# A graph-attention kernel: the one-hots over edge targets move from VectorE to GpSimd

## The chip, the cores and the metric

The program runs on one core of one Trainium2 chip. The metric is the device time of one execution in microseconds; lower is better. Five engines work side by side, each on its own queue of instructions: TensorE (PE in the profile, with PEld for its weight loads), VectorE (DVE), ScalarE (ACT), GpSimd (POOL) and SyncE (SP, which here issues DMAs). They meet through semaphores: an instruction raises one when it is done, and another engine waits until it has reached a value.

## The reference, cut to what matters

A graph network of 3125 nodes and 50000 edges, followed by a mixture of experts. The part that the change touches is the score of each edge:

```python
xp = (x @ W).reshape(N, H, C)                        # 4 heads of 256
a_src = jnp.einsum('nhc,hc->nh', xp, att_src)
a_dst = jnp.einsum('nhc,hc->nh', xp, att_dst)
...
e = jax.nn.leaky_relu(a_src[src] + a_dst[dst], NEG_SLOPE)
m = jax.ops.segment_max(e, dst, num_segments=N)
ee = jnp.exp(e - m[dst])
```

Each edge needs two gathers of four numbers: the source's term and the target's term. The edges are sorted by target.

## The kernel before, in words

The nodes lie in 25 blocks of 125 rows. The edges are cut into 416 visits of up to 128 edges each; a visit has edges of one target block only, so a target's place within its block is a number from 0 to 124. The gathers of the edge scores are done by matrix products with one-hots. For each visit the kernel keeps two rows of 128 numbers in HBM: the low part of each edge's source (`lo_d`; the high part, one of 25, is picked later) and the local place of its target (`dloc_d`).

The edge-score stage goes over 8 chunks of 52 visits. A chunk's two rows, 6656 numbers of f16 each, are loaded to all 128 partitions by a broadcast DMA (`lo_b` and `dl_b`; two buffers, named `stage` and `one_hots` in the profile, used in turn). A one-hot is then made in place: each element is compared with the number of its partition (`is_equal` against `iota_col`). Chunk 0's rows are loaded and its one-hots made in the stage before (`build_first`).

- SyncE (`load`, L759 to L766): the loads of chunk i, first the row over sources and then that over targets. From chunk 2 on they wait until TensorE has finished chunk i-2, whose buffer they take. Both raise `s_row[p]` by 16, so a wait for 32 means both have landed.
- VectorE (`build`, L770): waits for both rows of a chunk, then makes the one-hots over sources (L772) and over targets (L773, which raises `s_oh`). The build of chunk i+1 stands in the queue four groups before the end of chunk i.
- TensorE (`body`, L846): waits for `s_oh`, then works through 13 groups of 4 visits. For a group it makes 8 products with the one-hots over sources into `s_ps` (L859) and 4 with those over targets into `d_ps` (L864); each of the two has two buffers. In chunks 0 and 1 it also makes parts of other products (`gram_part`) behind each group.
- VectorE (`body`, L776): for each group `pick` (L786) multiplies `s_ps` by the one-hots over the high part of the sources, and `total` (L796) sums the result one group later. `pick` sets an `s_ps` buffer free for TensorE.
- ScalarE (L819): copies `d_ps` out for each group.
- GpSimd has nothing to do in this stage.

Chunks 0 to 2 and 7 are written out for VectorE; 3 to 6 run in a loop of registers. After the stage come the segment maximum, the weighting of messages and the experts. In the weighting stage GpSimd issues gathers by index (L1044) and copies indices (L1039), while VectorE builds one-hots of 128x128 (L1075). In the experts GpSimd does likewise (L1371, L1693), while VectorE splits weights (L1396).

Of the kernel before, what the change touches and what calls it, by code (L numbers as in the profile page):

```python
# [35 lines left out]
ALU = mybir.AluOpType  # L36
# [62 lines left out]
def early(i, n):  # L99

    return isinstance(i, int) and i < n
# [68 lines left out]
def program(nc, x, src, dst, W, att_src, att_dst, bias, Wp, sim, temp, W1, b1, W2, b2, out):  # L170
# [14 lines left out]
    def sem(name):  # L185
        return ctx.enter_context(nc.semaphore(name))
# [9 lines left out]
    with ctx:  # L196
# [3 lines left out]
        iota_col = sbuf(ctx, "iota_col", [P, 1])  # L200
# [43 lines left out]
        s_st16, s_oh, s_hioh = sem("ed_st16"), sem("ed_oh"), sem("ed_hioh")  # L244
# [472 lines left out]
        with ExitStack() as c:  # L717
# [8 lines left out]
            v_all = psum(c, "v_ps", [P, 4, 512])  # L726
            w_ps, m_ps = v_all[:, 0:FIRST, :], v_all[:, 3, 0:KD * NX].rearrange("p (k e) -> p k e", e=NX)
            s_gr, s_ghi, s_glo, s_m = sem("gr_mm"), sem("gr_hi"), sem("gr_lo"), sem("gr_msim")
            s_grp, s_got, s_got_d, s_sel = sem("ed_grp"), sem("ed_got"), sem("ed_got_d"), sem("ed_sel")
            GR = CHUNK // 4  # L730

# [24 lines left out]
            with nc.Block() as block:  # L756
                @block.sync
                def _(sp):
                    def load(i, p):  # L759
                        if i >= 2:  # L760
                            sp.wait_ge(s_grp, GR * (i - 1))
                        for t, d in ((lo_b, lo_d), (dl_b, dloc_d)):
                            sp.dma_start(t[p], d[CHUNK * i:CHUNK * (i + 1), :].partition_broadcast(P)).then_inc(s_row[p], 16)

                    for i in range(1, 8):
                        load(i, i % 2)  # L766

                @block.vector
                def _(dve):
                    def build(i, j, p):  # L770
                        dve.wait_ge(s_row[p], 32 * (j + 1))
                        dve.tensor_scalar(lo_b[p], lo_b[p], iota_col[:, 0:1], None, ALU.is_equal)  # L772
                        dve.tensor_scalar(dl_b[p], dl_b[p], iota_col[:, 0:1], None,  # L773
                                          ALU.is_equal).then_inc(s_oh, 1)

                    def body(i, j, p):  # L776
                        for q in range(GR):
                            if q == GR - 4 and not (isinstance(i, int) and i == 7):
                                build(i + 1, j + p, 1 - p)
                            n = GR * i + q  # L780
                            b = (p + q) % 2

                            if not early(n, 2):
                                dve.wait_ge(s_got, n - 1)
                            dve.wait_ge(s_grp, n + 1)
                            dve.tensor_tensor(pick[:, b, :, :, :], s_ps[b][:, :, :].rearrange("k v (a h) -> k v h a", h=HEADS),  # L786
                                              hi_oh[:, four(n), :].unsqueeze(2).broadcast_to([P, 4, HEADS, HI]), ALU.mult).then_inc(s_sel, 1)
                            if not early(n, 1):
                                total(n - 1, 1 - b)

                    def four(n):
                        return slice(4 * n, 4 * n + 4) if isinstance(n, int) else bass.ds(4 * n, 4)

                    def total(n, b):
                        dve.wait_ge(s_sel, n + 1)
                        dve.tensor_reduce(sT[:, four(n), :], pick[:, b, :, :, :], AX.X, ALU.add).then_inc(s_got, 1)  # L796

                    dve.wait_ge(s_hioh, 8)
                    dve.memset(Msim_f[:, 2 * KD * NX:], 0.0)
                    for i in range(3):  # L800
                        body(i, i // 2, i % 2)
                    with dve.Fori(1, 3) as j:
                        body(2 * j + 1, j, 1)
                        body(2 * j + 2, j + 1, 0)
                    dve.wait_ge(s_m, 1)
                    dve.tensor_scalar(Msim[:, 0, :, :], m_ps[:, :, :], 1.0 / WS, None, ALU.mult).then_inc(s_glo, 1)
                    dve.wait_ge(s_glo, 1)
                    dve.scalar_tensor_tensor(Msim[:, 1, :, :], m_ps[:, :, :], 1.0 / WS, Msim[:, 0, :, :], ALU.mult, ALU.subtract)
                    for n in range(FIRST):
                        gram_low(dve, n, w_ps[:, n, :])  # L810
                    body(7, 3, 1)
                    total(8 * GR - 1, (8 * GR - 1) % 2)
                    dve.wait_ge(s_got_d, VISITS // 4)
                    dve.tensor_tensor(dT[:, :, :], d_p[:, :, 0, :], d_p[:, :, 1, :], ALU.add)

                @block.scalar
                def _(act):
                    def body(n, j, p):
                        act.wait_ge(s_grp, n + 1)  # L819
                        d = d_p[:, 4 * n:4 * n + 4, :, :] if isinstance(n, int) else d_p[:, bass.ds(4 * n, 4), :, :]  # L820
                        act.activation(d, d_ps[p][:, 0:16 * HEADS].rearrange("k (v n h) -> k v n h", v=4, n=2), ACT.Copy).then_inc(s_got_d, 1)  # L821
                    for n in range(2 * GR + 2):
                        body(n, n // 2, n % 2)
                    for n in range(FIRST):
                        gram_high(act, n, w_ps[:, n, :])
                    with act.Fori(GR + 1, VISITS // 8) as j:
                        body(2 * j, j, 0)
                        body(2 * j + 1, j, 1)

                @block.tensor  # L830
                def _(pe):
                    def gram_part(n):

                        if n < KD:
                            ins = product(pe, m_ps[:, n, :], Wp_p[:, :, :, n * P:(n + 1) * P], simT, range(KD), KD)
                            if n == KD - 1:
                                ins.then_inc(s_m, 1)
                        piece, k = (n - 2) // KD, (n - 2) % KD
                        if 0 <= piece < FIRST:
                            i, at, parts = PIECES[piece]  # L840
                            end = parts[-1][1]
                            ins = product(pe, w_ps[:, piece, 0:end - at], Wp_p[:, :, :, i * P:(i + 1) * P], Wp_p[:, :, :, at:end], (k,), KD)
                            if k == KD - 1:
                                ins.then_inc(s_gr, 1)

                    def body(i, j, p):  # L846
                        pe.wait_ge(s_oh, i + 1)
                        for q in range(GR):
                            n = GR * i + q
                            at_n = slice(4 * n, 4 * n + 4) if isinstance(n, int) else bass.ds(4 * n, 4)  # L850
                            _, block_of = nc.values_load_multi_w_load_instructions(
                                blocks_i[:, at_n], engines=[mybir.EngineType.PE], min_val=0, max_val=BLOCKS - 1,
                                skip_runtime_bounds_check_because="the table counts the borders at or below a visit, of which there are BLOCKS - 1")
                            if not early(n, 2):
                                pe.wait_ge(s_sel, n - 1)
                            for u in range(4):
                                for part in range(2):
                                    h0 = 2 * HEADS * part
                                    pe.matmul(s_ps[(p + q) % 2][:, u, :].rearrange("k (a h) -> k a h", h=HEADS), lo_b[p][0:ROWS, 4 * q + u, :],  # L859
                                              st16[:, :, h0:h0 + HEADS], start=(part == 0), stop=(part == 1))  # L860
                            if not early(n, 2):
                                pe.wait_ge(s_got_d, n - 1)
                            for u in range(4):
                                ins = pe.matmul(d_ps[(p + q) % 2][:, 4 * HEADS * u:4 * HEADS * (u + 1)], dl_b[p][0:ROWS, 4 * q + u, :],  # L864
                                                st16[:, bass.ds(block_of[u], 1), :].squeeze(1), start=True, stop=True)
                            ins.then_inc(s_grp, 1)
                            if early(i, 2):
                                gram_part(n)
                    steps(pe, 8, body)


# [1028 lines left out]
```

## Time and profile before

| | |
|---|---|
| median of 3 runs | 2202.01 us (2200.63 to 2206.1) |
| the profiled execution | 2200.48 us, span 2198.8 us |
| PE busy | 1905.7 us (87%) |
| DVE busy | 1500.8 us (68%) |
| ACT busy | 1132.6 us (52%) |
| POOL busy | 713.8 us (32%) |
| edge-score stage | from about 330 to about 489 us of the span |

The busy times are those of the whole program; stages differ much from each other. Time in the profile counts from the span's start. A duration in a row of one engine runs from where the engine took the instruction up to its end. A letter f16 or f32 is the type of the elements, and 128x6656 is partitions by elements.

### The profile page before, as it was taken

What the parts mean: (1) busy time and instruction counts of PE and PEld (TensorE: products, weight loads), DVE (VectorE), ACT (ScalarE), POOL (GpSimd) and SP (SyncE); (2) the same over time, 40 slices, a digit from 0 to 9 for tenths busy, and PEclk for the clock granted to TensorE, in tenths of its full rate; (3) what the DMA queues carried; (4) which work ended last, traced back from release to release, by engine and by line L of the source; (5) the groups of instructions that cost most, each with busy time, mean ns of one, the idle gap of its engine ahead of it and who ended that gap; (6) DMA issues with size and microseconds to landing.
All of it is one profiled execution on the core that took longest, in us unless ns stands there. A gap on an engine that the chain in (4) does not pass through costs nothing. (4 is left out here: it accounts for less than half of the span.)

```text
span 2198.8 us, 53326 instructions
## 1 busy us (share of the span) xinstructions
PE 1905.7 (87%) x14846; PEld 1297.1 (59%) x14847; DVE 1500.8 (68%) x4369; ACT 1132.6 (52%) x2499; POOL 713.8 (32%) x941
## 2 busy tenths in 40 slices
PE   6999977656799999999995788846999999999997
PEld 4666546553688788888885555533444454445553
DVE  7988967887677777777776999966344344443333
ACT  4444421110588788887885666645344343443332
POOL 1020000000466666666663111103333333333332
PEclk9999997557999999999998899977999999999999
DMA  7444434410699999999997777764755655645541
GB/s 279 129 147 146 147 122 188 183 66 0 231 355 358 354 362 355 345 359 356 345 361 251 216 223 221 207 220 153 252 218 174 245 204 174 238 162 170 175 159 67
DMA packets 136014, 490.15 MB, mean 223 GB/s; under 512 B 17250, under 2 KB 17458, under 8 KB 133760
## 3 DMA queue, kind: packets, MB, share of 16 engines
q0 software_dynamic: 99168, 347.42, 46.1%
q1 hardware_dynamic: 36768, 141.71, 17.9%
q8 instruction: 47, 0.77, 0.1%
q14 instruction: 31, 0.25, 0.0%
HBM read 419.17 MB, written 81.17 MB: 228 GB/s over the span
## 5 line engine op out<-in xcount | busy, mean ns | idle before, releaser
L1122 PE MATMUL main_ps<-rows,O 128*128 128x256 f16 x4992 | 573.5, 273 | 46.9 <-DVE acc L1058 28.7
L1105 ACT ACTIVATE O<-O,pk 128x128 f16<-128x128 f16 x1664 | 499.3, 387 | 119.6 <-DVE O L1075 117.6
L1122 PEld LDWEIGHTS main_ps<-rows,O 128*128 128x128 f16 x4992 | 464.1, 98 | 113.3 <-DVE acc L1058 33.8
L1044 POOL DMA_INDIRECT rows<-projected,idx x416 | 395.1, 950 | 195.3 <-issue 81.0
L1079 DVE TENSOR_SCALAR O<-O,pk 128x128 f16<-128x128 f16 x1664 | 319.5, 269 | 14.8
L1807 PE MATMUL x_h<-w_p,gram 128*128 x1344 | 303.7, 383 | 18.3 <-ACT gram L1760 9.0
L1822 PE MATMUL x_o<-w_p,gram 128*128 x1344 | 308.0, 379 | 1.4 <-ACT gram L1776 1.4
L1856 PE MATMUL pj_ps<-gram,xsT 128*125 128x512 f16 x1200 | 271.6, 385 | 7.3 <-ACT xsT L402 4.1
L1807 PEld LDWEIGHTS x_h<-w_p,gram 128*128 128x128 f16 x1344 | 130.9, 99 | 168.5 <-issue 26.9
L1856 PEld LDWEIGHTS pj_ps<-gram,xsT 128*125 128x125 f16 x1200 | 163.1, 139 | 103.5 <-ACT xsT L402 6.9
L1822 PEld LDWEIGHTS x_o<-w_p,gram 128*128 128x128 f16 x1344 | 129.2, 98 | 147.1 <-issue 1.6
L1768 ACT ACTIVATE h_g<-h_b 128x512 f32<-128x512 f32 x56 | 35.3, 630 | 303.2 <-DVE h_b L1740 303.2
L1730 DVE SCALAR_TENSOR_TENSOR x_o<-x_o,b_t 128x1024 f32<-128x1024 f32 x56 | 69.0, 1232 | 162.0 <-PE x_o L1822 118.1
L1705 POOL DMA_INDIRECT out_dram<-x_y,xi x56 | 57.5, 1027 | 352.0 <-DVE x_y L1733 352.0
L1865 PE MATMUL n_pj<-gram,PK 128*128 128x512 f16 (+3 forms) x900 | 153.8, 330 | 1.9 <-ACT PK L1318 1.9
L1075 DVE TENSOR_SCALAR O<-iota,pk 128x128 f16<-128x128 f16 x416 | 113.0, 272 | 58.7 <-PE small_ps L1127 29.1
L1760 ACT ACTIVATE gram<-x_tr 128x2048 f16<-128x2048 f16 x56 | 104.8, 1871 | 50.8 <-PE x_tr L1874 50.8
L1865 PEld LDWEIGHTS n_pj<-gram,PK 128*128 128x128 f16 x900 | 83.7, 99 | 69.0 <-issue 3.5
L1740 DVE SCALAR_TENSOR_TENSOR h_b<-x_h,b_b 128x512 f32<-128x512 f32 x56 | 38.6, 690 | 105.8 <-PE x_h L1807 102.6
L1733 DVE SCALAR_TENSOR_TENSOR x_y<-x_o,gate_of_slot,x_y 128x1024 f32<-128x1024 f32 x56 | 71.9, 1284 | 43.2 <-DMA x_y<-out_dram,xi 33.5
L1039 POOL COPY idx<-srcT 128x4 int32 (+1 forms) x104 | 20.9, 201 | 244.5 <-SPq L1031 242.0
L821 ACT ACTIVATE d_p<-d_ps 128x64 f32 (+1 forms) x104 | 23.3, 224 | 142.2 <-PE d_ps L864 142.2
(348 smaller groups left out, 2524.6 us busy)
## 6 DMA issues: line engine op xcount, KB each, us to landing
w_f<-in_L_ffn_W_dram SPq DMA_DIRECT2D x14, 2048.0 KB, 13.9
b_t<-in_L_ffn_b_dram SPq DMA_DIRECT2D x56, 512.0 KB, 3.6
projected_f<-xp_f POOLq DMA_DIRECT2D x25, 500.0 KB, 3.7
projected<-xp POOLq DMA_DIRECT2D x25, 500.0 KB, 4.6
out_dram<-n_x POOLq DMA_DIRECT2D x25, 500.0 KB, 7.9
x_after_gnn_normed<-PK POOLq DMA_DIRECT2D x25, 500.0 KB, 4.4
xt<-in_x_dram SPq DMA_DIRECT2D x24, 512.0 KB, 3.3
n_own<-projected_f SPq DMA_DIRECT2D x24, 512.0 KB, 6.4
```

Source lines behind the costliest of these rows:

```text
L1044: pool.indirect_dma_start(out=rows[:, 4 * p + k, :, :].rearrange("k n d -> k (n d)"), out_offset=None, in_=xp_d[:, :], in_offset=bass.Indi ...
L1075: dve.tensor_scalar(O[:, k, 0, :], iota16[:, :], pk[:, p, k, 0:1], None, ALU.is_equal).then_inc(s_oh, 1)
L1079: ins = dve.tensor_scalar(O[:, k, 1 + h, :], O[:, k, 0, :], pk[:, p, k, 1 + h:2 + h], None, ALU.mult)
L1105: ins = act.activation(O[:, k, 1 + HEADS + h, :], O[:, k, 0, :], ACT.Copy, scale=pk[:, p, k, w:w + 1])
L1122: pe.matmul(main_ps[:, h * C:(h + 1) * C], O[:, k, 1 + HEADS * a + h, :], rows[:, 4 * p + k, b, h * C:(h + 1) * C], start=first and h % 2 ...
L1730: dve.scalar_tensor_tensor(o_ps[:, p, :], o_ps[:, p, :], 1.0 / WS, b2_t[:, p, :], ALU.mult, ALU.add).then_inc(s_ob, 1)
L1733: dve.scalar_tensor_tensor(y[:, p, :], o_ps[:, p, :], at1(gateT, i), y[:, p, :], ALU.mult, ALU.add).then_inc(s_eo, 1)
L1760: act.activation(xgT[:, p, :, :, :], tr_ps[:, :, :, :], ACT.Copy).then_inc(s_xT, 1)
L1807: ins = pe.matmul(h_ps[:, :], xgT[:, p, a, k, :], w, start=(k == 0 and a == b), stop=(k == KD - 1 and a == 1))
L1822: ins = pe.matmul(o_ps[:, p, n * 512:(n + 1) * 512], hT[:, p, a, f, :], w, start=(f == 0 and a == b), stop=(f == KF - 1 and a == 1))
L1856: ins = pe.matmul(out, lhs[:, a, k, :], rhs[:, b, k, :], start=(k == 0 and a == b), stop=(k == last - 1 and a == 1))
L1865: ins = pe.matmul(out[:, cols], lhs[:, a, k, :], rhs[:, b, k, cols], start=(k == 0 and a == b), stop=True, skip_group_check=True)
```

## The change

The one-hots over targets of chunks 1 to 7 are made by GpSimd, one operation a chunk. GpSimd waits for the same landings as VectorE and raises a semaphore of its own, `s_ohd`. VectorE's build keeps the one-hots over sources. TensorE waits for both ahead of a chunk's first group, chunk 0 excepted.

```diff
+            s_ohd = sem("ed_target_one_hots")
...
                     def build(i, j, p):
                         dve.wait_ge(s_row[p], 32 * (j + 1))
-                        dve.tensor_scalar(lo_b[p], lo_b[p], iota_col[:, 0:1], None, ALU.is_equal)
-                        dve.tensor_scalar(dl_b[p], dl_b[p], iota_col[:, 0:1], None,
-                                          ALU.is_equal).then_inc(s_oh, 1)
+                        dve.tensor_scalar(lo_b[p], lo_b[p], iota_col[:, 0:1], None, ALU.is_equal).then_inc(s_oh, 1)
...
+                @block.gpsimd
+                def _(pool):
+                    for i in range(1, 8):
+                        pool.wait_ge(s_row[i % 2], 32 * (i // 2 + 1))
+                        pool.tensor_scalar(dl_b[i % 2], dl_b[i % 2], iota_col[:, 0:1], None, ALU.is_equal).then_inc(s_ohd, 1)
...
                     def body(i, j, p):
                         pe.wait_ge(s_oh, i + 1)
+                        if not early(i, 1):
+                            pe.wait_ge(s_ohd, i)
```

## Rows read from the trace of the kernel before

**Rows 1.** Busy us by engine in one chunk's stretch, then PEclk, DMA share, GB/s.
```profile
426.00:445.00 19.00, 12.24 (x156) 11.06 (x156) 16.23 (x29) 2.70 (x13) 0.00 (x0) 0.50 0.45 179
```

**Rows 2.** Waits of the stage, 328 to 490: us in total, times, longest.
```profile
PEld s_ps L859 <- DVE pick L786: 55.1, 77, 4.1
...
DVE pick L786 <- PE d_ps L864: 9.6, 11, 1.6
```

**Rows 3.** VectorE's groups in the stage, 328 to 488: busy us, mean ns | idle.
```profile
L786 DVE TENSOR_TENSOR pick<-s_ps,PK 128x400 f32<-128x400 f32 x104 | 59.7, 574 | 22.1 <-DVE sT L796 11.1 <-PE d_ps L864 9.6
L796 DVE TENSOR_REDUCE sT<-pick 128x16 f32<-128x400 f32 (+1 forms) x103 | 57.5, 558 | 0.0
```

**Rows 4.** VectorE's timeline, builds in chunks 0 to 4: start us, duration us.
```profile
347.83 1.95 DVE L772 TENSOR_SCALAR one_hots<-one_hots,iota_col 128x6656 f16<-128x6656 f16 x1
...
366.50 1.94 DVE L772 TENSOR_SCALAR stage<-stage,iota_col 128x6656 f16<-128x6656 f16 x1
368.36 1.95 DVE L773 TENSOR_SCALAR stage<-stage,iota_col 128x6656 f16<-128x6656 f16 x1
370.22 0.57 DVE L786 TENSOR_TENSOR pick<-s_ps,PK 128x400 f32<-128x400 f32 x1
...
384.64 1.95 DVE L772 TENSOR_SCALAR one_hots<-one_hots,iota_col 128x6656 f16<-128x6656 f16 x1 [0.37 <-DMA one_hots<-dst_local_by_visit]
...
404.15 1.94 DVE L772 TENSOR_SCALAR stage<-stage,iota_col 128x6656 f16<-128x6656 f16 x1
...
424.20 1.94 DVE L772 TENSOR_SCALAR one_hots<-one_hots,iota_col 128x6656 f16<-128x6656 f16 x1
```

**Rows 5.** SyncE's timeline, loads over targets issued in chunks 0, 1, 3, 4.
```profile
330.47 0.43 SPq L763 DMA_DIRECT2D one_hots<-dst_local_by_visit  x1
...
354.49 0.43 SPq L763 DMA_DIRECT2D stage<-dst_local_by_visit  x1
...
391.43 0.43 SPq L763 DMA_DIRECT2D stage<-dst_local_by_visit  x1
...
411.11 0.43 SPq L763 DMA_DIRECT2D one_hots<-dst_local_by_visit  x1
```

**Rows 6.** The same four loads, DMA view: KB, us from issue to landing.
```profile
one_hots<-dst_local_by_visit SPq DMA_DIRECT2D x1, 1664.0 KB, 11.3
...
stage<-dst_local_by_visit SPq DMA_DIRECT2D x1, 1664.0 KB, 11.4
...
stage<-dst_local_by_visit SPq DMA_DIRECT2D x1, 1664.0 KB, 11.3
...
one_hots<-dst_local_by_visit SPq DMA_DIRECT2D x1, 1664.0 KB, 10.1
```

**Rows 7.** GpSimd's groups over the span: busy us, mean ns | idle before.
```profile
L1039 POOL COPY idx<-srcT 128x4 int32 (+1 forms) x104 | 20.9, 201 | 244.5 <-SPq L1031 242.0 <-DMA rows<-projected,idx 1.6 <-issue 0.3
...
L1716 POOL MEMSET x_y<- 128x2048 f32 x1 | 1.8, 1827 | 0.0
...
L350 POOL TENSOR_SCALAR_AFFINE_SELECT shifted<-shifted 128x130 f32<-128x130 f32 x1 | 0.3, 307 | 0.0
...
L338 POOL MEMSET unit<- 128x1 f32 x1 | 0.1, 102 | 0.0
```

**Rows 8.** Timelines of VectorE and GpSimd in the experts, 1495 to 1560.
```profile
1504.55 0.20 POOL L1693 COPY xi<-token_of_slot 128x1 int32<-128x1 int32 x1
...
1533.30 8.90 DVE L1396 SCALAR_TENSOR_TENSOR w_p<-w_f,w_p 128x2048 f16<-128x2048 f32 x4 [1.31 <-ACT w_p L1389]
...
1533.93 1.70 POOL L1693 COPY xi<-token_of_slot 128x1 int32<-128x1 int32 x1
```

**Rows 9.** L1075's durations (min/median/max ns), and both engines' timelines near 704.
```profile
L1075 DVE TENSOR_SCALAR O<-iota,pk x416: 240/254/499, 566.4 to 1182.1; 128x128 f16<-128x128 f16 x139
...
703.86 0.94 POOL L1044 DMA_INDIRECT rows<-projected,idx  x1 [0.30 <-PE small_ps L1127]
...
704.36 0.46 DVE L1075 TENSOR_SCALAR O<-iota,pk 128x128 f16<-128x128 f16 x1
```

## The prediction

> **What bounds the kernel now.** I read the views in this order: the page for the total, the busy table by stretch for the edge-score stage (about 330 to 489 us), the waits of that stage, its groups by line, and then the timeline of one chunk after another beside the loads' time to landing. Last came the few places elsewhere in the program where GpSimd and VectorE work at the same time.
>
> The edge-score stage runs on VectorE. In a stretch of one chunk it is busy 16.23 of 19 us, TensorE 12.24 at the lower of its two clock levels, and GpSimd not at all [rows 1]. What TensorE's loads wait for there is VectorE's pick, 55.1 us in 77 waits, while VectorE waits for TensorE only 9.6 us in 11 [rows 2]. A chunk is 13 groups, each a pick of 574 ns and a total of 558 ns [rows 3], and, four groups before its end, the build of the next chunk's one-hots: two operations of 128x6656, over sources and over targets. The two start 1.86 us apart, and the next pick follows 1.86 us after the second [rows 4]. So while a build runs TensorE, with two score buffers, soon stands still: a microsecond taken off VectorE here is a microsecond off the end.
>
> **What the change takes away.** VectorE loses seven target builds (chunks 1 to 7; chunk 0's is made in the stage before and stays). Seven times 1.86 us is 13.0 us, all on the path. Nothing else on VectorE changes, and the source build keeps its place and its wait.
>
> **What it adds on GpSimd.** Seven operations on 6656 f16 elements a partition, each released by the landing of both rows of its chunk. Nothing is queued behind them on GpSimd in this stage, and no DMA is issued by it. The trace has no such operation, so its length T is bounded by rows. The longest plain GpSimd operation is a memset of 2048 elements in 1827 ns [rows 7]; scaled to 6656 that is 5.94 us. An upper end is the affine select, which also reads, compares and writes: 307 ns for 130 elements [rows 7], which would be 15.7 us if all of it were per element. With a fixed part of 102 ns (the memset of one element [rows 7]) it is 10.6 us, and with the 201 ns of a copy of four elements [rows 7], which is nearly all fixed cost, 106 ns remain for 130 elements, or 0.82 ns each: 5.6 us. The copy reads and writes as the new operation does, and its answer falls beside the memset's, so I take 5.94 us and keep 5.5 to 15.7.
>
> The Trainium skill, GPSIMD Engine Reference, section 3.1, puts a light one-input body at 1.03 cycles an element; at 1.2 GHz that is an estimate of 5.7 us, and the sum below would be 1.4 us less. Section 7 of that page tells of bodies that make a truth value and then select at 2.03 cycles where the loop is not unrolled, an estimate of 11.3 us, and the sum would be about 37 us more. No run here shows either.
>
> **When it can start.** The row over targets is issued second and lands 11.3 to 11.4 us after its issue in chunks 0 to 3, and about 10 us after in the last three, of which one stands in the rows [rows 5, 6]. So GpSimd starts at 341.77 (330.47 + 11.3) for chunk 1, 365.89 for chunk 2, 402.73 for chunk 4 and 421.21 for chunk 5. For chunk 3 VectorE itself sat idle for the landing until 384.64 [rows 4].
>
> **What the two do to each other.** VectorE's source build comes 0 to 3 us after GpSimd has started: at 366.50, 384.64, 404.15 and 424.20 [rows 4]. The trace shows that such neighbours wait for each other. At 1533.93 a GpSimd copy, 0.20 us elsewhere, took 1.70 us and ended at 1535.63; VectorE was then in the first of four operations that began at 1533.30 and take 8.90 us together, so the first ends near 1535.5 [rows 8]. The other way round, an f16 operation of VectorE's that builds a one-hot, of the same kind as the builds here, has a median of 254 ns and a maximum of 499 [rows 9]; the one at 704.36 took 0.46 us and ended at 704.82, when the GpSimd operation that began at 703.86 ended (704.80) [rows 9]. I therefore let the source build wait for the whole rest of GpSimd's operation.
>
> That the longer hold is whole is more than these short rows show: they show VectorE held for some 0.25 us at a time. The Trainium skill, SBUF — State Buffer, "Who interferes with whom", says that VectorE in its fast two-port modes and GpSimd contend for one pair of ports, and that the first to issue has it for the whole instruction. By that rule the delays are those of the next paragraph; if a hold never grew beyond 0.25 us, six of them would cost 1.5 us and the time would fall by 11.5.
>
> **The sum.** End of GpSimd's operation less the old start of the source build, per chunk in which it runs:
> chunk 0: 341.77 + 5.94 = 347.71, before 347.83: no delay.
> Chunk 1: 365.89 + 5.94 = 371.83, less 366.50: 5.33.
> Chunk 2: 384.64 + 5.94 = 390.58, less 384.64: 5.94.
> Chunk 3: 402.73 + 5.94 = 408.67, less 404.15: 4.52.
> Chunk 4: 421.21 + 5.94 = 427.15, less 424.20: 2.95; chunks 5 and 6 alike, so 8.85 for three.
> Together 24.64 us of new stall on VectorE, against 13.02 saved: +11.6. Later chunks only shift, since each load is released by TensorE's progress and the distances within a chunk stay. TensorE's new wait costs nothing here: GpSimd is done before the source build is, and VectorE's build still ends last. TensorE runs at the lower clock in this stretch already [rows 1], so more idling takes nothing from it there. The profiled execution took 2200.48 us in all (span 2198.8 and 1.7 around it), 1.5 under the median of 2202.01: 2200.5 + 11.6 = 2212.1. I forecast 2212.
>
> Bounds of this case: at T = 5.5, and VectorE winning the tie in chunk 2 (both wait there for the same landing; then GpSimd ends at 384.64 + 1.95 + 5.94 = 392.5, but VectorE is not held, some 2.5 us better), 2207. At T = 8 six chunks pay 2.06 more each and chunk 0 pays 1.9: 2226. If GpSimd held the picks and totals too, VectorE would stop from the landing on: 0.6, 0, 1.4 and three times 3.0 us more, 2223.
>
> **Rivals.**
> *Held, and GpSimd slow* (T = 10.6). Six chunks pay 4.66 more, chunk 0 pays 4.54: +44, 2245; at 15.7 it is +80, 2280. For it: the comparison, and the bare affine-select row. Against it: the copy's fixed cost.
> *No hold* (the other side). The two engines overlap freely, T is 5.94, and the 13.0 us are gained, less 1 to 2 where GpSimd ends after VectorE's shorter build and TensorE wants the chunk (chunk 2: 390.58 against a build that would end at 386.5 and two groups of 1.1 us): 2189. It decides wherever the stall of a source build stays below 1.86 us on average, which with full holds would need T under 4.0 us (11.6 / 6 = 1.94 less than 5.94). Against it: rows 8 and 9. For it: no row shows a hold of VectorE longer than a quarter of a microsecond.
> *No hold, GpSimd slow* (T = 10.6). TensorE then waits for the target one-hots: landing some 11.7 us into a chunk (10.5 in the later ones) plus 10.6 is 21.1 to 22.3, against a chunk of about 17.8 (19.68 from load to load [rows 5], less 1.86). As the next load is issued by TensorE's finished groups and not by GpSimd, the lateness of 3.3 to 4.5 us returns only every other chunk, some 12 us in all: 2199, no change.
> *A partial hold*, in which GpSimd lets VectorE in between pieces of its operation: between 2194 and 2208.
>
> **How the numbers follow.** A measurement of this kernel can tell about 0.3%, or 6.6 us, from no change: faster is below 2195.4, slower above 2208.6. Held at T of 5.5 to 8: 0.47, its own range 2207 to 2226, of which 0.05 lies within 0.3%. Held and slow: 0.18. No hold: 0.20, nearly all faster. No hold and slow: 0.07. Partial: 0.08, most of it within. That makes faster 0.21, same 0.17, slower 0.62. The range reaches from the free overlap to the held case with T = 10.6: 2188 to 2246, with about 0.1 left out on either side.
>
> **What would show it.** Seven GpSimd operations of 128x6656, near 5.9 us each, that start at the landings. On VectorE one build a chunk, and in six of seven it lasts not 1.95 us but 4.9 to 7.9, ending with GpSimd's. A chunk of 21 to 23 us from load to load in the middle of the stage, against 19.7 before [rows 5], and the stage's end some 12 us later. If the builds keep 1.95 us and the chunks shrink to about 18, the hold is wrong; if TensorE's longest waits in the stage name GpSimd, T is far longer than I take it or the hold is absent. The forecast is wrong above all if the hold does not last, or if GpSimd needs other than 5.5 to 8 us.

## The result and the profile after

The changed kernel takes 2278.78 us (median of 8 runs), against 2199.99 us before (also 8 runs): a ratio of 1.0354, with a 95% interval of 1.0337 to 1.037. It is 79 us slower. The forecast was 2212 with a range of 2188 to 2246: the direction was right, the size was not.

The profiled execution has a span of 2275.7 us, 76.9 more than before. Nearly all of it arises in the edge-score stage. The operation on VectorE that ends it, the sum of the target terms (dT), starts here in the kernel before:

```profile
488.90 3.61 DVE L814 TENSOR_TENSOR dT<-d_p 128x3328 f32<-128x3328 f32 x1
```

and here in the changed kernel, 74.9 us later:

```profile
563.78 3.61 DVE L813 TENSOR_TENSOR dT<-d_p 128x3328 f32<-128x3328 f32 x1
```

GpSimd's new operations in the changed kernel's timeline (start us, duration us), all seven. Rows 7 had nothing like them:

```profile
341.20 17.12 POOL L819 TENSOR_SCALAR one_hots<-one_hots,iota_col 128x6656 f16<-128x6656 f16 x1 [18.36 <-DMA one_hots<-dst_local_by_visit]
375.48 17.09 POOL L819 TENSOR_SCALAR stage<-stage,iota_col 128x6656 f16<-128x6656 f16 x1 [17.16 <-DMA stage<-dst_local_by_visit]
408.76 18.85 POOL L819 TENSOR_SCALAR one_hots<-one_hots,iota_col 128x6656 f16<-128x6656 f16 x1 [16.18 <-DMA one_hots<-dst_local_by_visit]
427.60 17.09 POOL L819 TENSOR_SCALAR stage<-stage,iota_col 128x6656 f16<-128x6656 f16 x1
460.18 17.09 POOL L819 TENSOR_SCALAR one_hots<-one_hots,iota_col 128x6656 f16<-128x6656 f16 x1 [15.50 <-DMA one_hots<-dst_local_by_visit]
492.00 17.09 POOL L819 TENSOR_SCALAR stage<-stage,iota_col 128x6656 f16<-128x6656 f16 x1 [14.73 <-DMA stage<-dst_local_by_visit]
524.14 17.09 POOL L819 TENSOR_SCALAR one_hots<-one_hots,iota_col 128x6656 f16<-128x6656 f16 x1 [15.05 <-DMA one_hots<-dst_local_by_visit]
```

Each takes 17.09 us, not 5.94. VectorE's source builds in the same timeline, which answer to [rows 4]:

```profile
346.92 13.15 DVE L773 TENSOR_SCALAR one_hots<-one_hots,iota_col 128x6656 f16<-128x6656 f16 x1
375.66 18.66 DVE L773 TENSOR_SCALAR stage<-stage,iota_col 128x6656 f16<-128x6656 f16 x1
408.70 1.95 DVE L773 TENSOR_SCALAR one_hots<-one_hots,iota_col 128x6656 f16<-128x6656 f16 x1 [0.43 <-DMA one_hots<-dst_local_by_visit]
440.67 5.76 DVE L773 TENSOR_SCALAR stage<-stage,iota_col 128x6656 f16<-128x6656 f16 x1
462.68 16.34 DVE L773 TENSOR_SCALAR one_hots<-one_hots,iota_col 128x6656 f16<-128x6656 f16 x1
495.25 15.58 DVE L773 TENSOR_SCALAR stage<-stage,iota_col 128x6656 f16<-128x6656 f16 x1
527.07 15.91 DVE L773 TENSOR_SCALAR one_hots<-one_hots,iota_col 128x6656 f16<-128x6656 f16 x1
```

Put the two lists side by side. GpSimd's second operation ends at 375.48 + 17.09 = 392.57; VectorE's build, which began beside it at 375.66, ends at 394.32, 1.75 us later. It stood still until GpSimd was done and then took about its usual time (1.95 us); the profile counts the hold into the row's duration. Six of the seven builds read like this. Less 1.95 us each, they were held for 11.2, 16.7, 3.8, 14.4, 13.6 and 14.0 us, together 73.7. In the third, both waited for one landing and VectorE was first by 0.06 us. There GpSimd is held (18.85 us instead of 17.09), and the price appears one step later, in TensorE's and VectorE's rows behind it:

```profile
428.36 0.84 PE L866 MATMUL s_ps<-node_terms_parts,one_hots 125*128 125x100 f16 x8 [15.12 <-POOL one_hots L819]
...
429.45 0.57 DVE L785 TENSOR_TENSOR pick<-s_ps,PK 128x400 f32<-128x400 f32 x1 [14.59 <-PE d_ps L871]
```

TensorE waits 15.12 us for the target one-hots, and VectorE, without scores to pick, 14.59 us for TensorE. Held builds and that idle time come to 88.3 us; less the 13.0 saved, 75.3. The stage's end moved by 74.9 and its first load was issued 0.7 us earlier, so the stage grew by 75.5. The account closes to within 0.3 us. The waits of the stage name VectorE first, as in [rows 2], because TensorE waits for the pick that stands behind a held build:

```profile
PEld s_ps L866 <- DVE pick L785: 113.8, 70, 18.9
...
PE s_ps L866 <- POOL one_hots L819: 15.1, 1, 15.1
```

A reader who goes by the name alone would look for a slow VectorE. The engine that sets the pace is GpSimd, and among TensorE's waits its name stands just once.

### The profile page after: what moved, and what is told of

Read it like the earlier page. It is cut to its first block and busy times, and to the rows that moved or that the text cites. A ratio compares the mean times of both kernels' runs of the same rounds, so it can differ in the third digit from the quotient of the medians.

```text
span 2275.7 us, 53333 instructions
## 1 busy us (share of the span) xinstructions
PE 1910.4 (84%) x14846; PEld 1298.0 (57%) x14847; DVE 1560.1 (69%) x4362; ACT 1132.4 (50%) x2499; POOL 836.4 (37%) x948
## 5 line engine op out<-in xcount | busy, mean ns | idle before, releaser
L378 POOL DMA_DIRECT2D projected_f<-xp_f x25 | 13.2, 527 | 245.4 <-ACT xp_f L396 245.4
```

## The experiments

Each is compared with further runs of the kernel before; their medians are 2200.95 us for the first four and 2202.45 us for the last four.

**Where the 17 us come from.** The kernel before, with short GpSimd operations added on a scratch tile, in the pauses between VectorE's builds:

```diff
+                    link = Chain(pool, sem("probe"))
+                    half = probe16[:, 0:576]
+                    n16, n32 = probe16[:, 0:1152], probe[:, 0:576]
+                    pool.wait_ge(s_oh, 2)
+                    link(pool.memset(probe[:, :], 0.0))
+                    link(pool.memset(n16, 0.0))
+                    link(pool.tensor_scalar(n16, n16, col, None, eq))
+                    link(pool.tensor_scalar(half, half, col, None, eq))
+                    pool.wait_ge(s_oh, 3)
+                    link(pool.tensor_scalar(n16, n16, 3.0, None, eq))
...
+                    link(pool.tensor_tensor(n16, n16, probe16[:, 1152:2304], ALU.subtract))
...
+                    link(pool.affine_select(out=n32, in_=n32, compare_op=ALU.not_equal, fill=1.0, base=1,
+                                       pattern=[[-1, 576]], channel_multiplier=1))
```

> The kernel before, with short GpSimd operations on a scratch tile added in the edge-score stage, each set released by the end of one of VectorE's builds, so that VectorE holds none of them. Nothing of the kernel's own work is changed. The question is why the changed kernel's operation took 17.09 us for 6656 elements, 2.57 ns each. Theory A (every one-input tensor_scalar of GpSimd costs this): all tensor_scalar forms lie near 2.57 ns an element, so 1152 f16 elements near 3.0 us and 576 near 1.5 us, whatever the type, the scalar (pointer or constant) and the operation. Rival B (the comparison is dear): is_equal near 2.57, multiply near 0.85 to 1.7. Rival C (f16 is dear): f32 forms near 0.85 to 1.3 ns, f16 ones near 2.57. Affine select: 0.82 ns an element if the fixed cost assumed in the forecast was right (0.67 us for 576), 2.36 if it has almost none (1.4 us). Time of the kernel: that of before within 0.5%.

One run took 2197.03 us, against 2197.47 to 2204.70 in the runs of before: no cost of the added operations shows in it. GpSimd's timeline, in the order of the code; lines 834, 835 and 839 multiply, all other TENSOR_SCALAR lines compare for equality, and those without iota_col among their inputs take a constant:

```profile
352.11 1.06 POOL L826 MEMSET probe<- 128x1152 f32 x1 [28.20 <-DVE one_hots L775]
...
354.39 3.22 POOL L828 TENSOR_SCALAR probe<-probe,iota_col 128x1152 f16<-128x1152 f16 x1
357.70 1.73 POOL L829 TENSOR_SCALAR probe<-probe,iota_col 128x576 f16<-128x576 f16 x1
370.88 3.12 POOL L831 TENSOR_SCALAR probe<-probe 128x1152 f16<-128x1152 f16 x1 [11.46 <-DVE stage L775]
374.10 1.72 POOL L832 TENSOR_SCALAR probe<-probe,iota_col 128x576 f32<-128x576 f32 x1
389.03 3.20 POOL L834 TENSOR_SCALAR probe<-probe,iota_col 128x1152 f16<-128x1152 f16 x1 [13.21 <-DVE one_hots L775]
392.32 3.12 POOL L835 TENSOR_SCALAR probe<-probe 128x1152 f16<-128x1152 f16 x1
408.51 1.14 POOL L837 COPY probe<-probe 128x1152 f16<-128x1152 f16 x1 [13.07 <-DVE stage L775]
409.72 0.67 POOL L838 COPY probe<-probe 128x576 f32<-128x576 f32 x1
410.48 1.72 POOL L839 TENSOR_SCALAR probe<-probe,iota_col 128x576 f32<-128x576 f32 x1
428.58 2.37 POOL L841 TENSOR_TENSOR probe<-probe 128x1152 f16<-128x1152 f16 x1 [16.37 <-DVE one_hots L775]
448.70 0.67 POOL L843 TENSOR_SCALAR_AFFINE_SELECT probe<-probe 128x576 f32<-128x576 f32 x1 [17.75 <-DVE stage L775]
...
```

Theory A holds. From 576 to 1152 elements the comparison grows by 1.49 us, 2.59 ns an element. Neither the type (1.73 and 1.72 us for f16 and f32), nor the operation (3.22 to compare, 3.20 to multiply), nor the scalar (3.12 for a constant) changes it by more than a few per cent. Rivals B and C fall. Nor do VectorE's picks slow it: in the changed kernel GpSimd's operation took 17.09 us beside a VectorE that stood still (from 375.48) and the same 17.09 us beside one that was picking (from 427.60). Copy, memset and affine select are another class: about 1 ns an element, fixed cost included. The affine select of 576 elements took 0.67 us, so the forecast's reading of its short row, 0.82 ns an element behind a large fixed cost, was near. It was the wrong relative: a `tensor_scalar`, which looks alike in the code (read, compare, write), took 1.72 us for the same 576 f32 elements, 2.6 times as long. What inside GpSimd makes it so isn't shown.

**The length that the forecast assumed.** 18 of 52 visits at 2.6 ns an element are 6 us:

```diff
-                        dve.tensor_scalar(lo_b[p], lo_b[p], iota_col[:, 0:1], None, ALU.is_equal).then_inc(s_oh, 1)
+                        dve.tensor_scalar(lo_b[p], lo_b[p], iota_col[:, 0:1], None, ALU.is_equal)
+                        dve.tensor_scalar(dl_b[p][:, 18:, :], dl_b[p][:, 18:, :], iota_col[:, 0:1], None,
+                                          ALU.is_equal).then_inc(s_oh, 1)
...
-                        pool.tensor_scalar(dl_b[i % 2], dl_b[i % 2], iota_col[:, 0:1], None, ALU.is_equal).then_inc(s_ohd, 1)
+                        pool.tensor_scalar(dl_b[i % 2][:, 0:18, :], dl_b[i % 2][:, 0:18, :], iota_col[:, 0:1], None, ALU.is_equal).then_inc(s_ohd, 1)
```

> The changed kernel with GpSimd making only the first 18 of a chunk's 52 target one-hots, still from the landing on; VectorE makes the other 34 in a second operation behind its source build. At 2.57 ns an element GpSimd's operation is 5.92 us, the length on which the forecast was built. Theory (only the length was mis-sized; the hold and the sum around it stand): GpSimd near 5.9 us, VectorE's source builds stretched to its end in five or six of seven chunks, stall of some 24 us, saving of 18/52 of 13.0 = 4.5 us, so 20 us slower than before, about 2220. Rival (a hold grows only behind long operations, or the loss came from TensorE's wait alone): builds of 1.95 us, 2195.

It took 2225.18 us, a ratio of 1.0108 (1.0091 to 1.0125). GpSimd's operations took 6.10 to 6.13 us, and one, which VectorE held, 7.85. VectorE's timeline; L773 is the source build, L774 its 34 target visits:

```profile
346.76 2.12 DVE L773 TENSOR_SCALAR one_hots<-one_hots,iota_col 128x6656 f16<-128x6656 f16 x1
...
365.00 7.44 DVE L773 TENSOR_SCALAR stage<-stage,iota_col 128x6656 f16<-128x6656 f16 x1
372.36 1.33 DVE L774 TENSOR_SCALAR stage<-stage,iota_col 128x4352 f16<-128x4352 f16 x1
388.02 1.95 DVE L773 TENSOR_SCALAR one_hots<-one_hots,iota_col 128x6656 f16<-128x6656 f16 x1 [0.36 <-DMA one_hots<-dst_local_by_visit]
389.89 7.19 DVE L774 TENSOR_SCALAR one_hots<-one_hots,iota_col 128x4352 f16<-128x4352 f16 x1
412.76 6.43 DVE L773 TENSOR_SCALAR stage<-stage,iota_col 128x6656 f16<-128x6656 f16 x1
...
436.71 4.89 DVE L773 TENSOR_SCALAR one_hots<-one_hots,iota_col 128x6656 f16<-128x6656 f16 x1
...
459.09 4.87 DVE L773 TENSOR_SCALAR stage<-stage,iota_col 128x6656 f16<-128x6656 f16 x1
...
481.45 4.75 DVE L773 TENSOR_SCALAR one_hots<-one_hots,iota_col 128x6656 f16<-128x6656 f16 x1
```

Beyond 1.95 us (1.33 for L774) the stalls are 0.2, 5.5, 5.9, 4.5, 2.9, 2.9 and 2.8 us: 24.7 in all. The forecast's sum for a T of 5.94 us had 0, 5.33, 5.94, 4.52 and three times 2.95, 24.6 in all. With the length as assumed, the sum around it comes out, stall by stall, with one reservation: in the third VectorE won the tie, and the 5.9 us fell on its second operation (389.89), which the changed kernel does not have. The stage ends 19.4 us later than before (its dT starts at 508.26) and its first load is issued 0.9 earlier, so it grew by 20.2 us: 24.7 less the 4.5 saved. The loss that was expected for the kernel, 20 us, is the lower end of what the interval allows (20.0 to 27.5 us).

**Is it the fast form that is held?** VectorE's build takes 1.95 us for 6656 elements, 0.29 ns each; that is called the fast form here. In this run the source build also writes a sum nobody reads, which makes it slower:

```diff
-                        dve.tensor_scalar(lo_b[p], lo_b[p], iota_col[:, 0:1], None, ALU.is_equal).then_inc(s_oh, 1)
+                        dve.tensor_scalar(lo_b[p], lo_b[p], iota_col[:, 0:1], None, ALU.is_equal, ALU.add,
+                                          accum_out=oh_sum[:, 0:1]).then_inc(s_oh, 1)
```

> The changed kernel, but VectorE's source build also writes its sum to a scratch column (accumulator output), a form of the same operation that should not run in the fast two-port way. Same one-hots. Theory (the hold comes from the fast form sharing ports with GpSimd): the source build takes its own time, 3.5 to 7 us, the same in every chunk and never stretched to GpSimd's end; TensorE's wait for the target one-hots (landing plus 17.1 us) is then the limit in every other chunk; 2230 to 2250. Rival (GpSimd holds any VectorE operation on f16 in SBUF, or something else stretched it): the builds still end with GpSimd's operation, 13 us and more, 2280 or above.

2238.45 us, a ratio of 1.0166 (1.0149 to 1.0183). VectorE and GpSimd in its timelines:

```profile
347.58 7.14 DVE L774 TENSOR_SCALAR_CACHE_REDUCE one_hots<-one_hots,iota_col 128x6656 f16<-128x6656 f16 x1
370.19 7.13 DVE L774 TENSOR_SCALAR_CACHE_REDUCE stage<-stage,iota_col 128x6656 f16<-128x6656 f16 x1
...
341.75 17.12 POOL L821 TENSOR_SCALAR one_hots<-one_hots,iota_col 128x6656 f16<-128x6656 f16 x1 [18.51 <-DMA one_hots<-dst_local_by_visit]
370.24 17.10 POOL L821 TENSOR_SCALAR stage<-stage,iota_col 128x6656 f16<-128x6656 f16 x1 [11.36 <-DMA stage<-dst_local_by_visit]
```

The first build lies wholly inside GpSimd's first operation (341.75 to 358.87) and takes 7.14 us (1.07 ns an element), as all seven do within 0.01. A form 3.7 times slower, run beside GpSimd, makes the kernel 40 us faster than the fast form that is held. So it is the fast form of the build that is held, and this slower one is not. What is left of the loss is VectorE's longer builds, some 36 us for seven, and TensorE's waits for GpSimd, in this kernel's stage 19.4 us in three waits for the buffer `stage` and 1.2 in one for `one_hots`; the 13.0 us saved stand against them.

**Only the order undone.** GpSimd waits for VectorE's build:

```diff
-                        pool.wait_ge(s_row[i % 2], 32 * (i // 2 + 1))
+                        pool.wait_ge(s_oh, i + 1)
```

> The changed kernel, but GpSimd's operation waits for VectorE's source build of the same chunk, so that it can never hold it. Theory (two causes, each enough: the hold, and behind it a 17 us operation on the way to TensorE): builds back to 1.95 us, but TensorE waits for GpSimd in each of seven chunks; from build to build about 13.4 + 1.9 + 17.1 = 32 us, as long as the changed kernel's 31 to 34; 2280 to 2295. Rival (the hold is the whole loss): stalls of VectorE go and nothing takes their place, 2190 to 2205.

2287.55 us, a ratio of 1.0388 (1.0371 to 1.0406): slower than the change itself. Its VectorE and GpSimd rows, then its waits:

```profile
380.06 1.94 DVE L773 TENSOR_SCALAR stage<-stage,iota_col 128x6656 f16<-128x6656 f16 x1
410.73 1.94 DVE L773 TENSOR_SCALAR one_hots<-one_hots,iota_col 128x6656 f16<-128x6656 f16 x1
...
382.10 17.10 POOL L819 TENSOR_SCALAR stage<-stage,iota_col 128x6656 f16<-128x6656 f16 x1 [15.08 <-DVE stage L773]
...
PE s_ps L866 <- POOL one_hots L819: 60.3, 4, 15.3
PE s_ps L866 <- POOL stage L819: 45.8, 3, 15.4
```

No build is held, and TensorE waits 106 us in seven waits for GpSimd instead. From build to build it is 31 to 32 us, as the theory had it. So there are two walls, one behind the other: the hold, and 17 us of work between a chunk's landing and its first use.

**The saving alone.** Work left out: nobody makes the target one-hots of chunks 1 to 7, and TensorE uses those over sources in their place, so the kernel's output is no longer the reference's.

```diff
-                    for i in range(1, 8):
-                        pool.wait_ge(s_row[i % 2], 32 * (i // 2 + 1))
-                        pool.tensor_scalar(dl_b[i % 2], dl_b[i % 2], iota_col[:, 0:1], None, ALU.is_equal).then_inc(s_ohd, 1)
+                    pool.wait_ge(s_row[1], 32)
...
-                        if not early(i, 1):
-                            pe.wait_ge(s_ohd, i)
...
-                                ins = pe.matmul(d_ps[(p + q) % 2][:, 4 * HEADS * u:4 * HEADS * (u + 1)], dl_b[p][0:ROWS, 4 * q + u, :],
+                                ins = pe.matmul(d_ps[(p + q) % 2][:, 4 * HEADS * u:4 * HEADS * (u + 1)], lo_b[p][0:ROWS, 4 * q + u, :],
```

> Work left out: nobody makes the one-hots over targets of chunks 1 to 7, and TensorE takes those over sources in their place for the target products, so the numbers are others and every instruction but the seven builds is kept. It measures the saving term alone. Theory (13.0 us, all on the path): 2186 to 2190, ratio near 0.994. Rival (TensorE or the loads take over once VectorE is shorter): half of it, 2194.

2182.94 us, a ratio of 0.9913 (0.9898 to 0.9928), somewhat more than expected. In the trace the stage's last row is

```profile
474.37 3.61 DVE L813 TENSOR_TENSOR dT<-d_p 128x3328 f32<-128x3328 f32 x1
```

14.5 us earlier than before, 0.7 of which the stage began earlier. So the saving in the stage is 13.8 us where 13.0 was forecast, and the rival of half the saving falls. The kernel's gain is 19 us (16 to 22 by the interval). In the two traces the spans differ by 16.8 us: besides the 13.8, 0.7 ahead of the stage and 2.3 behind it. What makes these 3.0 us isn't settled.

**A split that fits.** VectorE builds first; GpSimd then makes the later groups in parts, and TensorE waits for each part only where it is needed. With `CUTS = [4, 9]`, that is groups 4 to 12 in two parts:

```diff
+            CUTS = [4, 9]
...
-                        dve.tensor_scalar(lo_b[p], lo_b[p], iota_col[:, 0:1], None, ALU.is_equal).then_inc(s_oh, 1)
+                        dve.tensor_scalar(lo_b[p], lo_b[p], iota_col[:, 0:1], None, ALU.is_equal)
+                        part = dl_b[p][:, 0:4 * CUTS[0], :]
+                        dve.tensor_scalar(part, part, iota_col[:, 0:1], None, ALU.is_equal).then_inc(s_oh, 1)
...
+                        pool.wait_ge(s_oh, i + 1)
+                        for a, b in zip(CUTS, CUTS[1:] + [GR]):
+                            part = dl_b[i % 2][:, 4 * a:4 * b, :]
+                            pool.tensor_scalar(part, part, iota_col[:, 0:1], None, ALU.is_equal).then_inc(s_ohd, 1)
...
+                            if q in CUTS and not early(i, 1):
+                                pe.wait_ge(s_ohd, len(CUTS) * (i - 1) + CUTS.index(q) + 1)
```

> GpSimd makes the target one-hots of groups 4 to 12 of each chunk in two operations (20 and 16 visits, some 6.8 and 5.4 us), started by the end of VectorE's build, which makes the sources and the targets of groups 0 to 3; TensorE waits for a part only ahead of the first group that needs it. Theory (the loss is length times place: 2.6 ns an element off the path and away from VectorE's fast operations costs nothing): builds never stretched, TensorE's waits for GpSimd near zero, saving some 1.26 us in each of seven chunks, 9 us, 2191 to 2194. Rival (GpSimd beside VectorE's picks and totals slows those too, or TensorE waits): 2200 or above.

2191.47 us, a ratio of 0.9958 (0.9945 to 0.9971): faster than both kernels. VectorE's and GpSimd's rows for one chunk, in the loop part; GpSimd's row holds both parts, 20 and 16 visits:

```profile
417.40 1.94 DVE L774 TENSOR_SCALAR one_hots<-one_hots,iota_col 128x6656 f16<-128x6656 f16 x1
419.26 0.74 DVE L776 TENSOR_SCALAR one_hots<-one_hots,iota_col 128x2048 f16<-128x2048 f16 x1
...
420.10 12.15 POOL L824 TENSOR_SCALAR one_hots<-one_hots,iota_col 128x2560 f16<-128x2560 f16 x2 [6.70 <-DVE one_hots L776]
```

GpSimd works from 420.10 to 432.25 and is done 4 us before VectorE's next build (436.24), which is not stretched; the waits of the stage have none of TensorE for GpSimd. GpSimd's operation is as slow as before, 2.6 ns an element on 36 of 52 visits, and here no engine waits for it.

The same with `CUTS = [3, 5, 8]`:

> The same with GpSimd from group 3 on, in three operations (8, 12 and 20 visits). Theory: saving 10/13 of 13.0 less what the shorter VectorE operation keeps of fixed cost, 10 us, 2190 to 2193, if every part is still in time; if TensorE waits for a part, the gain shrinks by it.

2193.59 us, 0.9966 (0.9954 to 0.9979); TensorE waits 3.7 us in three waits for a part. And with `CUTS = [2, 4, 7, 10]`:

> The same with GpSimd from group 2 on, in four operations (8, 12, 12 and 12 visits, 15.2 us in all, against 16.3 us from one build's end to the next build). Theory: up to 11 us saved, but the last part ends beside the next build and a little behind TensorE, so 2189 to 2195, no clear gain over the split from group 4.

2190.2 us, 0.9947 (0.9933 to 0.9962). The intervals of the three overlap, so none is shown to be the best. In the last one GpSimd just reaches the next build in two of the chunks, as expected: where its parts end at 365.11 (four from 349.83, 15.28 us), VectorE's build begins at 364.00 and is held for 0.9 us.

```profile
364.00 2.86 DVE L774 TENSOR_SCALAR stage<-stage,iota_col 128x6656 f16<-128x6656 f16 x1
...
349.83 15.28 POOL L824 TENSOR_SCALAR one_hots<-one_hots,iota_col 128x1024 f16<-128x1024 f16 x4 [26.80 <-DVE one_hots L776]
```

## Why the prediction was wrong

*What bounds the stage, and the saving of 13.0 us*: right. With the builds away the stage was 13.8 us shorter.

*The length T* of GpSimd's operation: this step failed. The forecast bounded it by a memset, a copy and an affine select, the GpSimd operations in the trace, and took 5.94 us. It was 17.09. The kernel before had no GpSimd `tensor_scalar`, and it costs 2.59 ns an element where those three cost about 1. Even the upper end, 15.7 us, was too low. That end came from a short row with all its fixed cost counted as cost per element; it lay nearer the truth by accident, since the affine select itself is cheap. The forecast's sign for a far longer T, TensorE's longest waits naming GpSimd, did not show either: most of the loss came as held builds (73.7 of the 88.3 us), and TensorE's longest wait, 18.9 us, names VectorE's pick.

The two figures that the forecast weighed from the Trainium skill, GPSIMD Engine Reference, sections 3.1 and 7 (1.03 and 2.03 cycles an element), gave estimates of 5.7 and 11.3 us. The traces agree with neither: 17.09 us for 6656 elements, and 3.22 less 1.73 us for 576.

*When GpSimd starts, and the hold*: right, and longer than any row of before could show. GpSimd starts at the landings (once, at 427.60, behind its own operation before), and builds were held to its end, up to 16.7 us. The Trainium skill, SBUF — State Buffer, "Who interferes with whom", has the first to issue keep the shared ports for its whole instruction. With this the traces agree: six builds ended 1.75 us after GpSimd, and the one operation that VectorE beat by 0.06 us took 18.85 us.

*The sum*: its form came out in the run with the assumed length (24.6 against 24.7 us), all but the tie in chunk 2. With 17.09 us in the place of 5.94 it gives stalls of 11.0, 16.5, 17.1, 15.7 and three times 14.1 us, less 13.0: +89.5, where the stage's end shows +74.9. The difference is in chunk 2 (the third build), whose tie VectorE won: its stall became a wait of 14.6 us, 2.5 less, as the forecast's bounds had it for that case. What they did not have is the step after. The next load had been issued ahead of that wait, at 413.63, so GpSimd's next operation ran from 427.60, 13.1 us before VectorE came to its build at 440.67, which was held for 3.8 us instead of 15.7. There "the distances within a chunk stay" did not hold.

*TensorE's new wait costs nothing here*: true of six chunks, not of chunk 2, where it waited 15.1 us.

*The range*: the rival "held, and GpSimd slow" names what happened, and its far end, 2280, is close to the 2278.78 measured. That closeness is luck: the T behind it is 1.4 us too short, and without the turn in chunk 2 the true T would have given 2290. The range was closed at that rival's middle, 2246, although the 15.7 us stood as the upper end of T. They belonged to the range.

## What to carry to other kernels

A price taken from another kind of operation on the same engine is no price, however alike the two look: where the rows have no such operation, keep the far end in the range, or measure the operation alone first. Before work is moved to GpSimd, list the VectorE operations of the kind that was held here and lay GpSimd's operation between them, not across them; its length then has to fit both that gap and the time until the result is used. A smaller move (36 to 44 of 52 visits), made in parts, started behind VectorE's build and waited for where each part is needed, turned a loss of 3.5% into a gain of 0.3 to 0.5%.

## What the runs showed of the hardware

- A GpSimd `tensor_scalar` cost 2.59 ns an element, the same within a few per cent for f16 and f32, comparing or multiplying, with a scalar from a column or a constant. A copy (1.14 us for 1152) and an affine select (0.67 us for 576) cost about 1 ns, a subtraction of two tiles 2.37 us for 1152.
- VectorE's fast f16 build stood still until GpSimd's operation was over, 16.7 us at most. Its picks, with one input in PSUM and one in SBUF, did not: 573 ns on average, as before (574, [rows 3]).
- The same build with an accumulator output took 7.13 us instead of 1.95 and was held in none of seven chunks.
